# Self-attention and the context's keys and values in one stage, with scores leaving PSUM through one VectorE addition

## The chip, the cores and the metric

The kernel runs on one core of a Trainium2 chip. The core has five engines with queues of their own: TensorE (PE in the rows; its weight loads are listed apart as PEld), VectorE (DVE), ScalarE (ACT), GpSimd (POOL) and SyncE (SP), which here only starts transfers. Each engine works through its queue in order, and one engine waits for another by semaphores. The metric is the time of one execution in device microseconds (us). Lower is better.

## The reference, cut to what matters

```python
# x: 32 x 64 x 512, ctx: 32 x 64 x 512; 2048 tokens in all
def self_attention(x):                      # 32 heads of 16, 8 key/value heads
    qkv = einsum("bsh,oh->bso", x, w_qkv) + b_qkv
    q, k = rope(q), rope(k)                 # k, v repeated for 4 query heads each
    scores = einsum("bqhd,bkhd->bhqk", q, k) * SM_SCALE
    scores = where(causal, scores, finfo.min)
    return einsum("bsh,oh->bso", softmax(scores) @ v, w_dense) + b_dense

def cross_attention(x, ctx):                # 32 heads of 128, 8 key/value heads
    q, k, v = x @ Wq, ctx @ Wk, ctx @ Wv
    q, k = rope(q, pos), rope(k, pos)
    return softmax(where(mask, -1e9, q @ k.T / sqrt(128))) @ v @ Wo

x = x + self_attention(layernorm(x))
x = x + cross_attention(layernorm(x), ctx)
x = x + feed_forward(layernorm(x))          # silu(gate) * up, then down
```

## The kernel before

The 2048 tokens are 16 tiles of 128, or four groups of four tiles (512 columns). The stages run one behind the other: a set-up (loads, and splitting weights into a high and a low part), `self_attention`, `cross_keys_values`, `cross_attention` and `feed_forward`. Nearly every product is made of three matmuls (`split3`, L114 to L116: high by high, low by high, high by low), and a product of 512 contracted rows is twelve matmuls of 512 columns.

**`self_attention`** is a loop over groups. The loop body is written out as 16 slots, 5 to 20, each with the steps of one softmax unit (two tiles by four of the 32 heads; 512 columns of scores) and a few steps of the projections. The list `steps` holds (kind, number, 0 or 1), where 1 means that the step belongs to the next group, and every engine runs the same list in the same order, doing its own part of each step. So the order within a slot is the order in each engine's queue: `norm` (every second slot), `turn`, `fill`, `split_pT`, `pv`, `softmax`, `score`, `mask`, then rotation, transposes, normalisation and the projections. The slots that belong to the next group run once ahead of the loop, and the rest of the last group runs once behind it.

A unit passes these steps. `mask` makes four copies of the query per unit, each with the rows of one head kept: the high half on VectorE (L708, `qm_h`), the low half on ScalarE (L611, `qm_l`). `score` is 24 matmuls of 64 columns that contract 128 rows. `fill` (POOL) writes the large negative number, VectorE copies the scores over it where the causal mask allows (L717) and takes the maximum (L720), POOL subtracts it (L663), ScalarE takes the exponential (L616). `turn` transposes the probabilities four times on TensorE (L532), ScalarE copies them out of PSUM (L621, `pta_h`), and VectorE forms the low half (L724, `pta_l`). `pv` is 24 matmuls of 17 columns into two banks (`psO`) that two units share, and `norm` is VectorE's: two reciprocals (L733) and two products (L739, `ona`) out of those banks. The first unit of the next pair may write the banks when `norm` has read them.

A projection (`proj`, eight a group) is twelve matmuls into one of two banks `psQ`, two ScalarE copies that swap the halves (L599, L600), two terms on VectorE (L701, L703), an addition on POOL (L645), a high half on ScalarE (L607) and a low half on POOL (L652). The key is projected four times, once for each block of query rows, so that the scores can contract all rows.

**`cross_keys_values`** has four banks of its own. It loads 16 chunks of the key and value weights (256 KB each) once and splits them (ScalarE L892, VectorE L930). A group is then four transposed context tiles (`ct`), eight key products and eight value products. A key product is followed by two ScalarE half copies (L906, L907), the cosine term (VectorE L948), the sine term (POOL L880), their sum (VectorE L954), a high half (ScalarE L918) and a low half (VectorE L957, `k_out`), and is stored in DRAM; a value product is copied by ScalarE (L912) and stored.

The wait of `pv` for the banks that `norm` reads, on TensorE:

```python
                    if g == 0:

                        pe.wait_ge(s_on.sem, s_on.back(i, n // 2, 1))
```

Of the kernel before, what the change touches and what calls it, by code (L numbers as in the profile page):

```python
# [16 lines left out]
F32 = mybir.dt.float32  # L17
F32R = mybir.dt.float32r
F16 = mybir.dt.float16
I32 = mybir.dt.int32  # L20
# [98 lines left out]
def build(nc, io, out):  # L119
# [3 lines left out]
    with outer:  # L123
# [23 lines left out]
        vscr = nc.dram_tensor("v_scratch", (T, G * HD_X), F32, kind="Internal").ap()  # L147

        q_b = small[:, 0:4]
        k_b = small[:, 4:8]  # L150
        q_bs = small[:, 8:12]
        k_bs = small[:, 12:16]
        hmask = small[:, 16:24]
        iota = small[:, 24:28]
        v_b = small[:, 28:29]
# [5 lines left out]
        wqk_h = at("wqk_h", WR, [KT * 1024], F32R)  # L161
        wqk_l = at("wqk_l", WR + 16, [KT * 1024], F32R)
        wd_h = at("wd_h", XT, [KT * D], F32R)
        wd_l = at("wd_l", XT + 8, [KT * D], F32R)
        wv_h = at("wv_h", XT + 48, [KT * P], F32R)
        wv_l = at("wv_l", XT + 50, [KT * P], F32R)
        cos_a = at("cos_a", F0, [S], F32)
        sin_a = at("sin_a", F0 + 0.25, [S], F32)
        causal = at("causal", F0 + 0.5, [S], I32)
        bd_row = at("bd_row", F0 + 1.25, [D], F32)  # L170
        A0 = F0 + 3.25


        consts_in = Signal(nc, outer, "consts_in", step=16)

# [3 lines left out]
        with ExitStack() as ctx:  # L179
            NCH = 15  # L180
            RING = 8
            TABLE = (3, 5, 7, 9)
            stage = at("stage0", XT + 32, [RING * 512], F32)
            pos_i = at("pos_i", ER + 8, [T], I32)
            pos_f = at("pos_f", ER + 16, [T], F32)
            pos_n = at("pos_n", A0, [T], F32)
            onehot = at("onehot", XT + 16, [4 * 512], F32R)
            tab_h = at("tab_h", XT + 24, [1024], F32R)
            tab_l = at("tab_l", XT + 28, [1024], F32R)
            mask_i = at("mask_i", ER + 24, [T], I32)  # L190
# [20 lines left out]
            for k2 in range(2):  # L211
                chunks.append((tabv[:, 2 * k2:2 * k2 + 2, :], (2, 256), tab_h[:, k2 * 512:k2 * 512 + 512],
                               tab_l[:, k2 * 512:k2 * 512 + 512]))
            for k in range(KT):
                for h in range(2):
                    c = k * 1024 + h * 512
                    chunks.append((io["w_qkv"][k * P:(k + 1) * P, h * 512:(h + 1) * 512], None,
                                   wqk_h[:, c:c + 512], wqk_l[:, c:c + 512]))
            chunks.append((io["w_qkv"].rearrange("(k p) n -> p k n", p=P)[:, :, 1024:1152], (KT, P),
                           wv_h[:, :], wv_l[:, :]))  # L220
# [4 lines left out]
            st = lambda c: stage[:, (c % RING) * 512:(c % RING) * 512 + 512]  # L225

            @block.sync
            def _(sp):
                sp.dma_start(pos_i[:, :], io["pos"].partition_broadcast(P)).then_inc(pos_in.sem, 16)
                xv = io["x"].rearrange("(t p) d -> p t d", p=P)  # L230
                for c, (src, shape, hi, lo) in enumerate(chunks):
# [6 lines left out]
                    dst = st(c) if shape is None else st(c).rearrange("p (a b) -> p a b", a=shape[0])  # L238
                    sp.dma_start(dst, src).then_inc(w_in[c % RING].sem, 16)

            @block.scalar
            def _(act):
                act.dma_start(ident[:, :], io["ident"]).then_inc(consts_in.sem, 16)
                act.dma_start(small[:, 0:29], io["small"]).then_inc(consts_in.sem, 16)
# [7 lines left out]
                for c, (src, shape, hi, lo) in enumerate(chunks):  # L252
                    act.wait_ge(w_in[c % RING].sem, w_in[c % RING].at(0, c // RING))
                    nc.scalar.activation(hi, st(c), ACT.Copy).then_inc(w_hi.sem, 1)
                    if c in TABLE:
                        q = TABLE.index(c)
                        act.wait_ge(tabp.sem, tabp.at(0, 2 * q))
                        nc.scalar.activation(cosx[:, q * GT:(q + 1) * GT], psT[2 * (q % 2)][:, :], ACT.Copy).then_inc(cosd.sem, 1)
# [5 lines left out]
            def _(v):  # L264
# [15 lines left out]
                for c, (src, shape, hi, lo) in enumerate(chunks):  # L280
# [6 lines left out]
                    if c in TABLE:  # L287
# [4 lines left out]
                        nc.vector.tensor_copy(sinx[:, q * GT:(q + 1) * GT], psT[2 * (q % 2) + 1][:, :]).then_inc(sind.sem, 1)  # L292
# [6 lines left out]
                nc.vector.tensor_copy(ident_b[:, :], ident[:, :])  # L299
                nc.vector.tensor_scalar(mask_b[:, :], mask_i[:, :], 0.0, FILL_X, ALU.is_equal, ALU.mult).then_inc(sind.sem, 1)  # L300
# [24 lines left out]
        self_attention(nc, at, io, locals())  # L325
        cross_keys_values(nc, at, io, locals())
# [5 lines left out]
def self_attention(nc, at, io, m):  # L332

    WR, XT, ER, A0 = m["WR"], m["XT"], m["ER"], m["A0"]
    wqk_h, wqk_l, wd_h, wd_l, wv_h, wv_l = (m[n] for n in ("wqk_h", "wqk_l", "wd_h", "wd_l", "wv_h", "wv_l"))
    xr, mv, rstd, stats, ident = m["xr"], m["mv"], m["rstd"], m["stats"], m["ident"]
    xt_h = at("xta_h", XT + 16, [KT * GT], F32R)  # L340
    xt_l = at("xta_l", XT + 24, [KT * GT], F32R)
    ct_h = at("cta_h", XT + 32, [2 * KT * P], F32R)
    ct_l = at("cta_l", XT + 36, [2 * KT * P], F32R)

    on = at("ona", XT + 40, [GROUP * D], F32)

    r16 = {n: at(n, A0 + 4 * i, [4 * GT], F16) for i, n in enumerate(("qa_h", "qa_l", "ka_h", "ka_l"))}
    A1 = A0 + 16
    t1 = at("t1a", A1, [2 * GT], F32)
    sw = at("swa", A1 + 4, [2 * GT], F32)  # L350

    VW = HD_SELF + 1
    va_h = at("va_h", A1 + 8, [GROUP * G * VW], F16)
# [13 lines left out]
    with ExitStack() as ctx:  # L367
# [3 lines left out]
        def sig(name, per):  # L371
            return Signal(nc, ctx, name, per, base=4)
# [16 lines left out]
        block = ctx.enter_context(nc.Block())  # L389

        UNITS, FIRST = 16, 5
# [1383 lines left out]
```

## Time and profile before

| | us |
|---|---|
| median of 3 runs (2123.61 to 2124.62) | 2124.41 |
| the profiled execution | 2124.25 |
| its span (first to last instruction) | 2122.5 |
| set-up, 0 to 54 | 54 |
| self-attention, 54 to 541 | 487 |
| context's keys and values, 541 to 753 | 212 |
| everything behind | 1369.5 |

Busy over the whole span: TensorE 1833.2 us (86%), VectorE 1435.3 (68%), ScalarE 1135.7 (54%), POOL 688.5 (32%). The profile's times are those of one execution; "idle before" of a group is the time that its engine stood ahead of these instructions, with what ended it. Matmuls are pipelined, so the distance between starts says more than their durations.

### The profile page before, as it was taken

How to read it: one execution, taken by the hardware profiler on the slowest of the kernel's cores; microseconds unless marked ns; L12 is line 12 of the kernel's file. 1: busy time of each engine (PE TensorE's matmuls, PEld its weight loads, DVE VectorE, ACT ScalarE, POOL GpSimd, SP SyncE). 2: the span in 40 equal slices, each digit the busy share in tenths (PEclk: the TensorE clock that was granted, in tenths of full speed). 3: DMA queues.
4: the chain of work that ended last, by engine and by line, in shares of the span. 5: the costliest groups of instructions: out<-in, count | busy, mean ns of one | idle time of the engine just before them, and what ended most of it. 6: DMA issues, size and time to landing. Idle time of an engine off the chain costs nothing. (4 is left out here: it accounts for less than half of the span.)

```text
span 2122.5 us, 36664 instructions
## 1 busy us (share of the span) xinstructions
PE 1833.2 (86%) x12128; PEld 1372.0 (65%) x12128; DVE 1435.3 (68%) x2299; ACT 1135.7 (54%) x2779; POOL 688.5 (32%) x606
## 2 busy tenths in 40 slices
PE   3767676866799959999999999999999968999998
PEld 2556565655677747777777777777777744555555
DVE  6698887968544555556656566665566657878776
ACT  2556464645444436555556555565555536666664
POOL 0444343432022212222222222222222204666665
PEclk9768787875899979999999999999999979999999
DMA  6000000000432221111102011110110021111102
GB/s 201 1 2 1 2 1 1 2 1 2 139 116 105 89 87 40 31 40 40 40 10 62 17 44 35 40 40 30 40 40 20 11 80 31 41 50 40 40 0 80
DMA packets 80907, 89.56 MB, mean 42 GB/s; under 512 B 10800, under 2 KB 55984, under 8 KB 80688
## 3 DMA queue, kind: packets, MB, share of 16 engines
q1 hardware_dynamic: 75824, 86.85, 12.8%
q10 hardware_dynamic: 4992, 1.49, 0.3%
q8 instruction: 58, 0.95, 0.2%
q14 instruction: 33, 0.27, 0.0%
HBM read 67.34 MB, written 20.97 MB: 42 GB/s over the span
## 5 line engine op out<-in xcount | busy, mean ns | idle before, releaser
L1356 POOL TENSOR_TENSOR swx<-swx,sinx 128x512 f32<-128x512 f32 x128 | 165.7, 1295 | 276.2 <-ACT swx L1307 276.2
L114 PE MATMUL psX<-wo_h,ot_h 128*128 128x512 f32 x512 | 209.3, 409 | 38.1 <-DVE x_res L1417 38.1
L1324 ACT ACTIVATE pr_x<-psX,mx_x 128x64 f32<-128x64 f32 x512 | 152.7, 330 | 136.9 <-DVE mx_x L1397 136.6
L114 PE MATMUL psX<-xtx_h,wq_h 128*128 128x512 f32 x512 | 214.1, 418 | 3.9 <-issue 3.9
L1362 POOL TENSOR_TENSOR pr_x<-pr_x,rinv_x 128x512 f32<-128x512 f32 x64 | 66.9, 1046 | 455.8 <-DVE rinv_x L1403 455.8
L1315 ACT ACTIVATE q_h<-t1x 128x512 f16<-128x512 f32 x128 | 80.8, 631 | 238.0 <-DVE t1x L1385 238.0
L115 PE MATMUL psX<-xtx_l,wq_h 128*128 128x512 f32 x512 | 201.9, 394 | 0.0
L116 PE MATMUL psX<-xtx_h,wq_l 128*128 128x512 f32 x512 | 201.8, 394 | 0.0
L115 PE MATMUL psX<-wo_l,ot_h 128*128 128x512 f32 x512 | 200.3, 391 | 0.0
L116 PE MATMUL psX<-wo_h,ot_l 128*128 128x512 f32 x512 | 200.0, 391 | 0.0
L1591 PE MATMUL psF<-xtf_h,wgu 128*128 128x512 f16 x448 | 173.8, 388 | 7.2 <-issue 2.8
L1592 PE MATMUL psF<-xtf_l,wgu 128*128 128x512 f16 x448 | 172.8, 386 | 0.0
L1379 DVE TENSOR_TENSOR t1x<-psX,cosx 128x512 f32<-128x512 f32 x128 | 88.5, 692 | 104.3 <-ACT swx L1307 104.3
L708 DVE TENSOR_SCALAR qm_h<-qa_h,small 128x256 f16<-128x256 f16 x256 | 152.8, 711 | 0.0
L1391 DVE TENSOR_TENSOR q_l<-t1x,q_h 128x512 f16<-128x512 f32 x128 | 88.6, 693 | 89.3 <-ACT q_h L1315 89.3
L114 PEld LDWEIGHTS psX<-wo_h,ot_h 128*128 128x128 f32 x512 | 96.5, 188 | 78.6 <-DVE ot_l L1411 37.3
L1385 DVE TENSOR_TENSOR t1x<-t1x,swx 128x512 f32<-128x512 f32 x128 | 136.9, 1069 | 0.0
L1417 DVE TENSOR_TENSOR x_res<-psX,x_res 128x512 f32<-128x512 f32 x128 | 87.9, 686 | 66.9 <-PE psX L116 66.9
L663 POOL TENSOR_TENSOR pr_a<-pr_a,mx_a 128x512 f32<-128x512 f32 x64 | 66.8, 1044 | 200.0 <-DVE mx_a L720 200.0
L114 PEld LDWEIGHTS psX<-xtx_h,wq_h 128*128 128x128 f32 x512 | 97.5, 190 | 31.0 <-issue 14.5
L1324 ACT ACTIVATION_READ_ACCUMULATOR pr_x<-psX,mx_x 128x1 f32 x512 | 113.6, 222 | 0.0
L116 PEld LDWEIGHTS psX<-xtx_h,wq_l 128*128 128x128 f32 x512 | 97.1, 190 | 21.9
(201 smaller groups left out, 5248.1 us busy)
## 6 DMA issues: line engine op xcount, KB each, us to landing
v_scratch<-v_out SPq DMA_DIRECT2D x32, 256.0 KB, 2.2
k_scratch<-k_out SPq DMA_DIRECT2D x32, 256.0 KB, 2.5
stage_x<-in_wq SPq DMA_DIRECT2D x32, 256.0 KB, 2.7
k_x<-k_scratch SPq DMA_DIRECT2D x32, 256.0 KB, 3.3
v_x<-v_scratch SPq DMA_DIRECT2D x32, 256.0 KB, 3.4
stage_x<-in_wo SPq DMA_DIRECT2D x32, 256.0 KB, 2.8
x_res<-in_x SPq DMA_DIRECT2D x4, 1024.0 KB, 13.8
ctx_in<-in_ctx SPq DMA_DIRECT2D x16, 256.0 KB, 3.8
```

Of the source, the lines that this page charges most:

```text
L114: nc.tensor.matmul(out, wh, xh, start=first, stop=False)
L115: nc.tensor.matmul(out, wh, xl, start=False, stop=False)
L116: return nc.tensor.matmul(out, wl, xh, start=False, stop=last)
L708: mask_heads(lambda dst, src, h: nc.vector.tensor_scalar(dst, src, h, None, ALU.mult), "qa_h", qm_h, n).then_inc(s_qmh.sem, 1)
L1324: last = nc.scalar.activation(pr[:, o:o + S], psS[n][:, c * S:(c + 1) * S], ACT.Exp, bias=mx[:, n * 8 + c:n * 8 + c + 1], accum_out=sums[: ...
L1356: nc.gpsimd.tensor_tensor(sw[:, o:o + GT], sw[:, o:o + GT], sinx[:, c:c + GT], ALU.mult).then_inc(s_t2.sem, 1)
L1379: nc.vector.tensor_tensor(t1[:, o:o + GT], psQ[n % 2][:, :], cosx[:, c:c + GT], ALU.mult).then_inc(s_t1.sem, 1)
L1385: nc.vector.tensor_tensor(t1[:, o:o + GT], t1[:, o:o + GT], sw[:, o:o + GT], ALU.add).then_inc(s_r.sem, 1)
L1391: nc.vector.tensor_tensor(lo, t1[:, o:o + GT].rearrange("p (c q) -> p c q", q=S), hi, ALU.subtract).then_inc(s_rl.sem, 1)
L1417: nc.vector.tensor_tensor(xr(y), psY[n % 2][:, :], xr(y), ALU.add).then_inc(s_xr.sem, 1)
L1591: nc.tensor.matmul(bank[:, :], w[:, wc:wc + P], xt_h[:, c:c + GT], start=True, stop=False)
L1592: nc.tensor.matmul(bank[:, :], w[:, wc:wc + P], xt_l[:, c:c + GT], start=False, stop=True).then_inc(s_z.sem, 1)
```

## The change

`self_attention` and `cross_keys_values` become one function, `self_attention_and_keys_values`, with one loop over groups and 16 slots a turn.

- The key is projected once for all heads: five projections a group instead of eight. The rotated key (`k_compact`) goes to a scratch in DRAM and comes back in 16 small loads a group (`spread`), which repeat it for the rows of the query heads.
- The masked query copies are made once per projection (four on ScalarE, L768, and four on VectorE, L895), not per unit. The scores contract 64 rows. The causal mask is added by one more matmul of 512 columns (L659).
- Scores leave PSUM without a copy: VectorE takes the negated maximum from PSUM (L905) and adds it from PSUM (L908); ScalarE's exponential follows. POOL has no fill and no subtraction.
- The eight key and eight value products of the context and its four transposed tiles are steps in the same slots (`ck`, `cv`, `ct`; `krope` is the rest of a key product's rotation). All products share three banks `psQ`; the transposed probabilities have one bank instead of two.
- Rings shrink: probabilities 4 to 2, `pta` 4 to 2, normalised input 2 to 1.
- The key and value weights no longer stay: their 16 chunks are loaded and split in every group (`w`; ScalarE L791, low halves on POOL), through two raw buffers.
- The sum of a key's two terms moves from VectorE to POOL (`krope`). A projection's swap is four copies of 32 rows (L756) instead of two of 64.
- The tables of the context's rotation go through DRAM (512 columns a group), the set-up has 12 chunks instead of 15, and the statistics of the next normalisation are gathered partly ahead of the last group.

```diff
-        PROJ = (10, 11, 11, 13, 14, 15, 17, 18)
-        V, V_TURN = 9, 17
+        PROJ = (-5, -4, 0, 4, 8)
+        SPREAD = (-2, -1, 3, 7)
+        V, V32, V_TURN = -2, -1, 1
+        CT = (4, 4, 5, 5)
+        KEY = (6, 7, 9, 10, 13, 15, 18, 19)
+        VALUE = (5, 6, 7, 9, 13, 14, 15, 17)
+        SPLIT = (2, 2, 3, 3, 3, 4, 7, 8, 10, 10, 11, 11, 11, 12, 14, 16)
 ...
-            unit("norm", 4, 8, 2)
-            unit("turn", 1)
-            unit("fill", -1)
-            unit("split_pT", 2)
-            unit("pv", 2)
-            unit("softmax", 0)
-            if s == V_TURN:
-                steps.append(("v_turn", 0, 1))
-            unit("score", -1)
-            unit("mask", -2)
+            unit("softmax", 0)
+            unit("turn", 1)
+            put("krope", KEY, 1)
+            unit("pv", 2)
+            unit("norm", 4, 8, 2)
+            put("v_turn", (V_TURN,))
+            unit("score", -1)
+            put("rope", PROJ, 1)
+            put("rope_lo", PROJ, 2)
+            put("spread", SPREAD)
+            put("cv", VALUE)
+            for n in range(4):
+                put("lnT", LN_T, only=n)
+                put("ln", LN, only=n + 1)
+                put("ln_lo", LN_T, only=n)
+            unit("y", 17, 4)
+            unit("dense", 16, 4)
+            put("ln", LN, only=0)
+            put("w", SPLIT)
+            put("ct", CT)
+            put("ck", KEY)
+            put("cs", (4,))
+            put("v", (V,))
+            put("v32", (V32,))
+            put("proj", PROJ)
 ...
-        psQ, psS, psP, psO = ps[0:2], ps[2:4], ps[4:6], ps[6:8]
+        psQ, psS, psP, psO = ps[0:3], ps[3:5], ps[5], ps[6:8]
 ...
+                    cm = m["causal_b"][:, :].rearrange("p (c k) -> p c k", c=1).to_broadcast([P, 8, S])
+                    nc.tensor.matmul(psS[g][:, :], m["ident_b"][:, :], cm, start=True, stop=False)
 ...
-                    v.wait_ge(s_fill.sem, s_fill.at(i, n))
-                    cm = m["causal"][:, :].rearrange("p (c k) -> p c k", c=1).to_broadcast([P, 8, S])
-                    v3 = pr[:, o:o + 512].rearrange("p (c k) -> p c k", k=S)
-                    settle(v, m)
-                    nc.vector.copy_predicated(v3, cm, psS[n % 2][:, :].rearrange("p (c k) -> p c k", k=S)).then_inc(s_pred.sem, 1)
-                    v.wait_ge(s_pred.sem, s_pred.at(i, n))
-                    v.wait_ge(s_sub.sem, s_sub.back(i, n, 4))
-                    nc.vector.tensor_reduce(mx[:, (n % 4) * 8:(n % 4) * 8 + 8], v3, AX_X, ALU.max).then_inc(s_mx.sem, 1)
+                    top = mx[:, (n % 2) * 8:(n % 2) * 8 + 8]
+                    v.wait_ge(s_S.sem, s_S.at(i, n))
+                    v.wait_ge(s_sub.sem, s_sub.back(i, n, 2))
+                    nc.vector.tensor_reduce(top, p3, AX_X, ALU.max, negate=True).then_inc(s_mx.sem, 1)
+                    v.wait_ge(s_mx.sem, s_mx.at(i, n))
+                    v.wait_ge(s_T.sem, s_T.back(i, n, 2))
+                    nc.vector.tensor_tensor(pr[:, o:o + 512].rearrange("p (c k) -> p c k", k=S), p3,
+                                            top.rearrange("p (c k) -> p c k", k=1).to_broadcast([P, 8, S]),
+                                            ALU.add).then_inc(s_sub.sem, 1)
 ...
+                    for r in range(4):
+                        last = nc.scalar.activation(sw[32 * r:32 * r + 32, o:o + GT],
+                                                    bank[use][32 * (r ^ 1):32 * (r ^ 1) + 32, :], ACT.Copy)
+                    last.then_inc(s_sw.sem, 1)
 ...
+                        for h in range(HPG):
+                            last = nc.scalar.activation(head(qm_h, j, h), batches(t1[:, o:o + GT]), ACT.Copy,
+                                                        scale=m["hmask"][:, h:h + 1])
 ...
+                if kind == "w":
+                    act.wait_ge(w_in[n % 2].sem, w_in[n % 2].at(i, n // 2))
+                    if CHUNK[n][0] == "v":
+                        act.wait_ge(v_p.sem, v_p.at(i, 4 * CHUNK[n][1] - 1))
+                    else:
+                        act.wait_ge(k_p.sem, k_p.at(i, CHUNK[n][1] - 2))
+                    nc.scalar.activation(chunk_place(n)[0], raw_of(n), ACT.Copy).then_inc(w_hi.sem, 1)
 ...
+                    pool.wait_ge(w_hi.sem, w_hi.at(i, n))
+                    nc.gpsimd.tensor_tensor(lo, raw_of(n), hi.bitcast(F32), ALU.subtract).then_inc(w_lo.sem, 1)
+                    pool.wait_ge(k_t1.sem, k_t1.at(i, n))
+                    pool.wait_ge(k_t2.sem, k_t2.at(i, n))
+                    nc.gpsimd.tensor_tensor(kt1[:, o:o + GT], kt1[:, o:o + GT], ksw[:, o:o + GT], ALU.add).then_inc(k_r.sem, 1)
```

On VectorE, a slot with `norm` in it. Before, the loop's first slot with it (`ona` is the normalised output, `pta_l` the low half of the transposed probabilities, `mx_a` the maxima):

```order
L733 RECIPROCAL rinv_a<-psA 128x8 x2
L739 TENSOR_TENSOR ona<-psA,rinv_a 128x2x64 x2
L724 TENSOR_TENSOR pta_l<-psA,pta_h 128x512
L712 REGISTER_ALU
L717 COPY_PREDICATED pr_a<-causal,psA 128x512
L720 TENSOR_REDUCE mx_a<-pr_a 128x8
L708 TENSOR_SCALAR qm_h<-qa_h,small 128x4x64 x4
```

After, slot 8, from the cosine term (L953, `t1k`) of the key product that ends slot 7:

```order
L953 TENSOR_TENSOR t1k<-psA,csx 128x512
L903 REGISTER_ALU
L905 TENSOR_REDUCE mx_a<-psA 128x8
L908 TENSOR_TENSOR pr_a<-psA,mx_a 128x512
L914 TENSOR_TENSOR pta_l<-psA,pta_h 128x512
L957 SCALAR_TENSOR_TENSOR k_out<-t1k,k_out 128x512
L923 RECIPROCAL rinv_a<-psA 128x8 x2
L925 REGISTER_ALU
L929 TENSOR_TENSOR ona<-psA,rinv_a 128x2x64 x2
```

The normalisation stood first in its slot and now stands last of the steps named here.

On TensorE, the same slot after, from the end of the key product of slot 7 (`ctx_h` by `wkx_h`) to `pv`:

```order
L115 MATMUL psA<-ctx_l,wkx_h 128x512
L116 MATMUL psA<-ctx_h,wkx_l 128x512
L671 REGISTER_ALU
L675 MATMUL psA<-ident,pr_a 128x128 [waits a_pT_lo,a_exp]
L675 MATMUL psA<-ident,pr_a 128x128 x3
L684 REGISTER_ALU [waits a_pT_lo]
L114 MATMUL psA<-va_h,pta_h 128x17 [waits a_o_normal]
L115 MATMUL psA<-va_l,pta_h 128x17
```

And before, from the end of the v projection to `pv`:

```order
L115 MATMUL psA<-xta_l,wv_h 128x512
L116 MATMUL psA<-xta_h,wv_l 128x512
L532 MATMUL psA<-ident,pr_a 128x128 [waits a_pT_lo,a_exp]
L532 MATMUL psA<-ident,pr_a 128x128 x3
L542 REGISTER_ALU [waits a_pT_lo]
L114 MATMUL psA<-va_h,pta_h 128x17 [waits a_o_normal]
```

TensorE's order and its waits (`a_o_normal` is the signal of `norm`) are alike; ahead of them stands a product of another stage.

On ScalarE, from slot 11 into slot 12 after (`wvx_h` and `wkx_h` are weight chunks, `swa` the swapped projection, `pr_a` the probabilities):

```order
L791 ACTIVATE wvx_h<-w_raw 128x512 [waits v_psum,k_w_in0]
L791 ACTIVATE wvx_h<-w_raw 128x512 [waits v_psum,k_w_in1]
L785 ISA
L791 ACTIVATE wkx_h<-w_raw 128x512 [waits k_psum,k_w_in0]
L752 REGISTER_ALU
L756 ACTIVATE swa<-psA 32x512 [waits a_roped,a_proj_psum]
L756 ACTIVATE swa<-psA 32x512 x3
L773 REGISTER_ALU
L774 ACTIVATE pr_a<-pr_a 128x512 [waits a_less_max]
L779 ACTIVATE pta_h<-psA 128x512 [waits a_o_psum,a_pT_psum]
```

Three weight chunks and four swap copies now stand ahead of the exponential of slot 12.

## Rows read from the trace of the kernel before

**Rows 1.** Windows by stage: length, busy us (count) by engine, granted PEclk, DMA share, GB/s.
```profile
54.00:541.00 487.00, 345.79 (x4096) 281.86 (x4096) 394.20 (x728) 253.59 (x517) 193.85 (x209) 0.76 0.01 1
541.00:753.00 212.00, 189.08 (x832) 155.52 (x832) 105.44 (x146) 93.48 (x162) 41.31 (x32) 0.95 0.35 119
62.00:67.00 5.00, 4.80 (x11) 3.84 (x12) 0.06 (x1) 0.00 (x0) 0.00 (x0) 0.50 0.02 3
```

**Rows 2.** Timeline, VectorE: start us, us, engine, line, op; normalisations, and `va_l` one turn apart.
```profile
54.26 1.00 DVE L676 TENSOR_SCALAR xna<-x_res,mv,rstd 128x512 f32<-128x512 f32 x2 [1.72 <-issue]
...
316.38 0.69 DVE L691 TENSOR_TENSOR va_l<-psA,va_h 128x512 f16<-128x512 f32 x1 [2.31 <-ACT va_h L594]
...
435.79 0.69 DVE L691 TENSOR_TENSOR va_l<-psA,va_h 128x512 f16<-128x512 f32 x1 [2.31 <-ACT va_h L594]
...
753.14 1.00 DVE L1040 TENSOR_SCALAR xn_x<-x_res,mv,rstd 128x512 f32<-128x512 f32 x2 [4.49 <-PEq L777]
```

**Rows 3.** Timeline, TensorE: matmuls of 512 columns, one pair at either clock.
```profile
62.76 0.63 PE L115 MATMUL psA<-xta_l,wv_h 128*128 128x512 f32 x1
63.19 0.63 PE L116 MATMUL psA<-xta_h,wv_l 128*128 128x512 f32 x1
...
300.42 0.39 PE L114 MATMUL psA<-xta_h,wqk_h 128*128 128x512 f32 x1
300.64 0.39 PE L115 MATMUL psA<-xta_l,wqk_h 128*128 128x512 f32 x1
```

**Rows 4.** Timeline, TensorE, one slot: first transposes, first pv, first score, what follows.
```profile
334.03 0.60 PE L532 MATMUL psA<-ident,pr_a 128*128 128x128 f32 x4
334.56 0.19 PE L114 MATMUL psA<-va_h,pta_h 64*128 64x17 f16 x2
...
334.96 0.20 PE L114 MATMUL psA<-ka_h,qm_h 128*128 128x64 f16 x1
...
335.67 0.63 PE L559 MATMUL psA<-ident,ona 128*128 128x128 f32 x4
```

**Rows 5.** Groups by line, 54 to 753: busy us, mean ns | idle before, what ended it.
```profile
L114 PEld LDWEIGHTS psA<-va_h,pta_h 64*128 64x128 f16 x512 | 21.6, 96 | 80.6 <-DVE pta_l L724 64.7 <-DVE ona L739 12.1 <-issue 3.9
...
L708 DVE TENSOR_SCALAR qm_h<-qa_h,small 128x256 f16<-128x256 f16 x256 | 152.8, 711 | 0.0
L611 ACT ACTIVATE qm_l<-qa_l,small 128x256 f16<-128x256 f16 x256 | 108.3, 494 | 0.1
```

**Rows 6.** Groups by line, 54 to 753: steps that the changed kernel also has.
```profile
L720 DVE TENSOR_REDUCE mx_a<-pr_a 128x8 f32<-128x512 f32 x64 | 43.9, 686 | 2.7
...
L645 POOL TENSOR_TENSOR t1a<-t1a,swa 128x512 f32<-128x512 f32 x32 | 41.1, 1284 | 67.1 <-DVE swa L703 67.1
L616 ACT ACTIVATE pr_a<-pr_a 128x512 f32<-128x512 f32 x64 | 40.2, 629 | 92.3 <-POOL pr_a L663 92.3
...
L621 ACT ACTIVATE pta_h<-psA 128x512 f16<-128x512 f32 x64 | 37.7, 589 | 27.4 <-PE psA L532 26.9
...
L957 DVE SCALAR_TENSOR_TENSOR k_out<-t1k,k_out 128x512 f16<-128x512 f32 x32 | 22.2, 693 | 23.0 <-ACT k_out L918 23.0
...
L906 ACT ACTIVATE swk<-psK 64x512 f32<-64x512 f32 x32 | 19.1, 596 | 23.5 <-PE psK L116 23.1
```

**Rows 7.** Timeline: a `norm` and a low half on VectorE; the pv that follows on TensorE.
```profile
302.23 0.27 DVE L733 RECIPROCAL rinv_a<-psA 128x8 f32<-128x8 f32 x2
302.54 0.49 DVE L739 TENSOR_TENSOR ona<-psA,rinv_a 128x128 f32<-128x128 f32 x2
...
312.02 0.68 DVE L724 TENSOR_TENSOR pta_l<-psA,pta_h 128x512 f16<-128x512 f32 x1
...
312.76 0.21 PE L114 MATMUL psA<-va_h,pta_h 64*128 64x17 f16 x2 [4.81 <-DVE pta_l L724]
```

**Rows 8.** One line: count, duration ns as min/median/max, first and last start.
```profile
L954 DVE TENSOR_TENSOR t1k<-t1k,swk x32: 683/1376/1509, 571.9 to 746.6; 128x512 f32<-128x512 f32 x32
```

**Rows 9.** DMA issues of the page: count, KB each, us from issue to landing.
```profile
stage_x<-in_wq SPq DMA_DIRECT2D x32, 256.0 KB, 2.7
```

More of the change, by code:

```diff
@@ L224, in build, with st @@
             assert len(chunks) == NCH
-            st = lambda c: stage[:, (c % RING) * 512:(c % RING) * 512 + 512]
+            def st(c):
+                flat, shape = stage[:, (c % RING) * 512:(c % RING) * 512 + 512], chunks[c][1]
+                return flat if shape is None else flat.rearrange("p (a b) -> p a b", a=shape[0])
             @block.sync
@@ L438, in readers, with program @@
         def readers(kind, n):
[L439 removed]
+            return {"lnT": (s_xl, n), "v": (s_v32, n), "v_turn": (s_vl, n), "proj": (s_t1, n), "dense": (s_cl, n),
+                    "y": (s_xr, n), "ct": (x_cl, n), "ck": (k_t1, n), "cv": (v_s, n)}[kind]
         class Products:
             def __init__(self, i):
[L445 to L446 removed]
+                self.turn, self.run = i, turn_steps(i)
             def __getitem__(self, use):
[L449 removed]
+                return psQ[uses.index(use) % 3]
             def last_reads(self, use):
[L452 to L460 removed]
+                n, turn = uses.index(use) - 3, self.turn
+                while n >= 0 and uses[n] not in self.run:
+                    n -= 3
+                if n < 0:
+                    n, turn = max(k for k in range(len(uses)) if k % 3 == n % 3), turn - 1
+                kind, event, ahead = uses[n]
+                signal, event = readers(kind, event)
+                return signal.sem, signal.at(turn + ahead, event)
+        def program(eng, step, before_last=lambda: None):
             def turn(i):
@@ L481, in _ @@
         @block.tensor
         def _(pe):
-            start(pe, s_xp, s_vp, s_vt, s_qp, s_S, s_T, s_O, s_cp, s_Y)
+            start(pe, s_xp, s_vp, s_vt, s_qp, s_S, s_T, s_O, s_cp, s_Y, x_cp, k_p, v_p)
             def step(i, kind, n, bank, use):
-                if kind in ("lnT", "v", "v_turn", "proj", "dense", "y"):
-                    for read, value in bank.last_reads(use):
-                        pe.wait_ge(read, value)
+                if kind in USES:
+                    pe.wait_ge(*bank.last_reads(use))
@@ L491, in step @@
                     for k in range(KT):
[L492 to L493 removed]
+                        last = nc.tensor.transpose(bank[use][:, k * P:(k + 1) * P], xn[:, k * P:(k + 1) * P], ident[:, :])
                     last.then_inc(s_xp.sem, 1)
@@ L996 @@
+            program(v, step, early)
+            v.wait_ge(s_st.sem, s_st.at(GROUPS - 1, 3))
+            for t in range(TILES - GROUP, TILES):
+                norm.aggregate(v, t)
+            norm.vector(v)
 class Rstd:
```

731 lines of the change are left out of this document (334 added, 397 removed).

## The prediction

> **What bounds the kernel now.** I read the stages first, then the stage that the change rebuilds, then one slot of it. The first normalisation of self-attention runs at 54.26 and that of cross-attention at 753.14 [rows 2], so self-attention and the context's keys and values together last 698.9 us. Everything behind 753 is untouched. In the self-attention window TensorE is busy 346 of 487 us and granted 0.76 of its clock; in the context window it is busy 189 of 212 us at 0.95 [rows 1]. The first is bound by hand-overs between engines, the second by TensorE. One turn of the self-attention loop (four tiles, 16 units) takes 435.79 - 316.38 = 119.4 us [rows 2]; of the rest of the stage only its start and end differ. The context's period is about a quarter of its 212 us, 51 us, since its first part splits weights. Where does TensorE wait in a slot? In its own queue the product with the values (pv) is what waits, 80.6 us over 64 slots, 64.7 of it for the low half of the transposed probabilities and only 12.1 for the normalised output (ona) [rows 5].
>
> **What TensorE has to do after.** Matmuls of 512 columns follow each other 0.22 to 0.23 apart at full clock and 0.43 apart at half [rows 3], so a product of twelve is 2.72 or 5.1. At full clock four transposes take 0.53, pv 0.40, a unit's scores 0.71 [rows 4]. A turn after has 26 products (5 projections, v, 4 dense, 8 key and 8 value products): 26 x 2.72 = 70.7. Sixteen slots of transposes, pv, scores and the new mask matmul of 512 columns (never seen; as a 512-column matmul 0.23) are 16 x 1.87 = 29.9. Thirteen further groups of transposes are 6.9. Sum 107.5 at full clock, against 119.4 + 51 = 170 that the two periods take before. So with perfect overlap much could be gained. The removed work is real: three projections a turn go, and of the masked copies, 64 a group on VectorE and as many on ScalarE (152.8 and 108.3 us in all [rows 5]), 16 a group are left on either engine, of 512 columns each. But it lies mostly beside TensorE's waits, and what counts is which wait ends last.
>
> The scores now contract 64 rows. Bounds: 0.71 as now, or near pv's 0.40, whose 24 matmuls contract 64 rows each [rows 4]. I take 0.71, since pv alternates between the two halves of the rows and all 24 of one unit here use the same half. The Trainium skill, page "TensorEngine Tiling (Array Packing)", section Key Properties, says that matmuls on different tiles of the array run in parallel; by that rule pairs on different halves would halve the scores, and the sum would be 16 x 0.35 = 6 us a turn lower. No run here shows it for scores.
>
> **The step that costs.** PV of an even slot overwrites the banks that the normalisation of the same slot reads, and waits for it; that was so before. Before, VectorE did that normalisation as the first work of its slot. After, it stands behind the maximum, the addition, the low half of the transposed probabilities and the low half of a key product (k_out). Scores and all products of the slot are queued behind pv on TensorE. And VectorE begins the slot only after the cosine term of the key product that closed the slot before, which itself waits for ScalarE's two half copies. So, counted from the end of that product: drain 0.2; two half copies 2 x 0.6 [rows 6]; cosine term 0.69 (as the low half of k_out); maximum 0.69; addition 0.69 (from PSUM; never seen, bounds 0.6 to 0.75 by the neighbours in rows 6; 0.69 is nearest); exponential 0.63; copy of the transposed probabilities 0.59 [rows 6]; its low half 0.68 [rows 7]; low half of the keys 0.69 [rows 6]; normalisation 0.80, from 302.23 to 303.03 [rows 7]. Sum 6.9. TensorE does only the transposes (0.53) in that time, so it stands for about 6.3. That is the plain case, in slots 8, 10, 16 and 18. (Before, the pv of rows 7 began 0.06 after its last release: nothing of VectorE's slot lay between.)
>
> Four even slots are longer, walked the same way, from the end of the last product to the normalisation: slot 6, 10.1 (the rotation of the last projection: four copies of 32 rows 2.4, two VectorE terms 1.5, an addition on POOL 1.28 [rows 6], four masked copies 2.2, then three more copies on ScalarE and three low halves on VectorE, against 5.6 of TensorE's work in slot 5); slot 12, 10.6 (the third weight chunk of a run has to wait until POOL has read the first, 1.2, and for its load, 0.5 + 2.7 [rows 9], and stands with four copies of 32 rows ahead of the exponential in ScalarE's queue); slot 14, 9.2 (four masked copies behind POOL's addition); slot 20, 9.6 (again a third chunk). The copies of 32 rows have no row; bounds 0.3 and 0.6: a copy of 64 rows takes 0.596 where one of 128 takes 0.589 [rows 6], so columns set it and I take 0.6. Eight waits: 4 x 6.8 + 39.5 - 8 x 0.53 = 62 us a turn. Three other waits, where a transposed tile waits for its bank or a dense product for its low half (slots 9, 10, 17), I put at 7.
>
> Behind a wait the clock is low: from 62 to 67 us, when TensorE starts again after the first normalisations, the granted clock is 0.50 [rows 1]. Half clock for pv, scores, mask and five matmuls costs 1.0 + 5 x 0.2 = 2.0 a wait, 16 a turn. It could cost nothing, or much more: if the new stage ran at the 0.76 of the old one, 107.5 would become 141, 17 more a turn than I take.
>
> A turn: 107.5 + 62 + 7 + 16 = 193 (192.5), where the two periods before take 170.
>
> **Start and end.** The set-up splits 12 chunks instead of 15, 3 x 0.6 = 1.8 sooner. The stage then needs: normalisations and transposes until the first product 8 us (54.26 to 62.2), the key projection at half clock 5.1, its copies 2.4, rotation 1.4 and 1.3, high half 0.6, low half on POOL 1.2, a store to DRAM 3.2 and four loads of copies 5.3 (from the 2.7 of a 256 KB load [rows 9] and 0.5 an issue): 28.5, and some 1 of gaps. Then come slots 16 to 20, about 8.3 each in this chain: 71.2 in all ahead of the loop. The last group has slots 5 to 20 without the work of a next one: 0.8 of a turn, 154, with the final statistics and the table load. The sum is 71.2 + 3 x 193 + 154 = 804, against 698.9: +105.3, less 1.8, +103.5. In general the difference is 71.2 + 3.8 T - 700.7 for a turn T; it is nought at T = 166. The profiled execution took 2124.25 (span 2122.5 and 1.75 around it), the median of the runs is 2124.41: the same. So 2124.25 + 103.5 = **2228 us**.
>
> **At nothing**: 48 more weight loads (256 KB each), 16 small loads for the keys a group and the tables' way through DRAM, since SP has little else to do and the loop is long; of the weights only the third of a run is late (counted above). The tables come back while the last group still computes. VectorE's part of the rotation is replaced by POOL's, and nothing else waits for POOL in plain slots.
>
> One thing is outside this sum. Where VectorE and POOL both work from SBUF, VectorE's addition L954 takes 0.683 at best and 1.376 in the median [rows 8]. POOL has some 52 us of work a turn after. The Trainium skill, page "SBUF — State Buffer", section "Who interferes with whom", says that a VectorE instruction with two SBUF inputs and a GpSimd instruction reading SBUF exclude each other; the trace agrees with that for L954. By that rule the 28 such instructions of a turn (masked low halves, low halves of keys, sine terms), each meeting POOL in about 27% of the time, would add 28 x 0.27 x 0.69 = 5 us a turn, an estimate, and the sum would be 20 higher.
>
> **Rivals.**
> A, most of the waits are hidden. VectorE gets to its even slot before the closing product has ended (a product's copies overlap the next front, or the three product banks let ScalarE run ahead), so that a wait is 3 and not 8 and the clock holds. T = 107.5 + 24 + 7 + 3.5 = 142: 2124 - 90 = 2034, its own range 1990 to 2110. For: three banks instead of two; before, waits per slot are 80.6 / 64 = 1.3 us [rows 5]. Against: the normalisation's place in VectorE's order, which nothing but that order sets.
> B, every slot is as long as its busiest engine (TensorE mostly): T = 114, 2124 - 196 = 1928. For: the steps of a turn, each by its row in rows 4 to 7, sum to about 86 on VectorE, 77 on ScalarE and 52 on POOL, below TensorE's 108. Against: it needs no in-order wait at all.
> C, slower still: the clock stays at 0.76 and POOL holds VectorE. T = 193 + 17 and more, 2290 and up.
> D, the gain and the waits cancel: T of 164.5 to 167.
>
> **How the numbers follow.** My forecast 0.63 (own range 2140 to 2300), C beyond 2300 0.04, D 0.05, A 0.22, B 0.06. The forecast lies on the slower side, as C does: 0.67. Faster 0.28. The range leaves out B and the lower quarter of A (0.06 + 0.06) and C above (0.04): 2020 to 2300. A difference of 0.2%, about 4 us, is what a measurement of this kernel can tell from no change.
>
> **What would show it.** Right: in the profile after, idle time of TensorE's pv weight loads released by the normalised output (ona), some 250 us in the stage instead of 12; a loop period near 193; a granted clock in the stage below 0.9; eight gaps of 6 to 10 us in a turn, all in even slots. Wrong: a period near 142 with gaps of 3, or pv released by the low half of the probabilities as before. If the period is 193 but the gaps stand before products (a bank or a weight chunk), the sum was right by luck. If the scores take 0.4, the part on 64 rows was wrong.

## The result and the profile after

The changed kernel takes 2307.36 us in the median (2305.38 to 2309.46, 4 runs), the kernel before on the same chip 2124.51 us: a ratio of 1.0859, 95% interval 1.084 to 1.0878. It is slower by 183 us. The forecast was 2228 us, slower by 103.5, with a range of 2020 to 2300: the direction was right, and the size was too small by 80 us, just outside the range.

The stage first. The timeline of the kernel after, VectorE's first normalisation of self-attention and of cross-attention, and ScalarE's `va_h` one loop turn apart (columns as in [rows 2]):

```profile
52.30 0.55 DVE L862 TENSOR_SCALAR xna<-x_res,mv,rstd 128x512 f32<-128x512 f32 x1 [2.01 <-issue]
...
287.32 0.59 ACT L750 ACTIVATE va_h<-psA 128x512 f16<-128x512 f32 x1
...
498.95 0.59 ACT L750 ACTIVATE va_h<-psA 128x512 f16<-128x512 f32 x1
...
937.16 1.00 DVE L1016 TENSOR_SCALAR xn_x<-x_res,mv,rstd 128x512 f32<-128x512 f32 x2 [8.10 <-PEq L376]
```

The stage lasts 937.16 - 52.30 = 884.9 us, where it was 698.9 [rows 2]; the set-up is 2.0 shorter, and what lies behind is as long as before (1369.0 against 1369.4). So 186.0 - 2.0 - 0.3 = 183.7, the difference of the two spans (2306.2 and 2122.5). A turn takes 211.6 us; the two periods before took about 170, and the forecast said 193.

What TensorE waited for in this one turn (line that waited, releaser, total us, times, longest):

```profile
PE psA L114 <- DVE ona L929: 64.4, 8, 12.4
PE psA L114 <- ACT v_out L812: 3.5, 1, 3.5
PE psA L631 <- DVE xna L862: 1.8, 2, 0.9
PE psA L675 <- issue: 1.6, 1, 1.6
PE psA L675 <- DVE pta_l L914: 0.4, 1, 0.4
PE psA L114 <- DVE t1a L887: 0.3, 1, 0.3
```

And the windows of that turn, of the time right behind one wait (slot 10: pv, mask, scores and the start of the next work), and of the like in slot 18 (columns as in [rows 1]):

```profile
391.60:603.20 211.60, 139.60 (x1214) 108.65 (x1213) 81.33 (x148) 74.34 (x131) 53.41 (x42) 0.77 0.17 54
...
411.80:416.93 5.13, 4.24 (x58) 3.29 (x58) 3.65 (x6) 0.60 (x1) 0.55 (x1) 0.50 0.14 51
...
511.40:515.80 4.40, 4.40 (x54) 3.46 (x55) 2.56 (x4) 0.00 (x0) 0.00 (x0) 0.50 0.00 0
```

The waits sum to 72.0, and 211.6 - 72.0 is the 139.6 that TensorE is busy. In the whole stage the matmuls of pv wait 242.2 us for the normalised output. Their weight loads, which the trace lists apart (`PEld`), wait 181.5 us for it, where they waited 12.1 before [rows 5]:

```profile
L114 PE MATMUL psA<-va_h,pta_h 64*128 64x17 f16 x512 | 27.7, 174 | 242.2 <-DVE ona L929 242.2
L114 PEld LDWEIGHTS psA<-va_h,pta_h 64*128 64x128 f16 x512 | 22.0, 97 | 255.5 <-DVE ona L929 181.5 <-issue 50.1 <-DVE pta_l L914 23.8
```

One release, step by step, in slot 10. The timelines of TensorE, ScalarE and VectorE from the end of a key product to pv:

```profile
404.55 0.63 PE L116 MATMUL psA<-ctx_h,wkx_l 128*128 128x512 f32 x1
...
405.21 0.59 ACT L802 ACTIVATE swk<-psA 64x512 f32<-64x512 f32 x1 [4.61 <-PE psA L116]
405.82 0.59 ACT L803 ACTIVATE swk<-psA 64x512 f32<-64x512 f32 x1
...
406.44 0.69 DVE L953 TENSOR_TENSOR t1k<-psA,csx 128x512 f32<-128x512 f32 x1 [4.54 <-ACT swk L803]
407.05 0.68 DVE L905 TENSOR_REDUCE mx_a<-psA 128x8 f32<-128x512 f32 x1
407.76 0.69 DVE L908 TENSOR_TENSOR pr_a<-psA,mx_a 128x512 f32<-128x512 f32 x1
...
408.49 0.63 ACT L774 ACTIVATE pr_a<-pr_a 128x512 f32<-128x512 f32 x1 [2.08 <-DVE pr_a L908]
409.02 0.58 ACT L779 ACTIVATE pta_h<-psA 128x512 f16<-128x512 f32 x1
...
409.63 0.69 DVE L914 TENSOR_TENSOR pta_l<-psA,pta_h 128x512 f16<-128x512 f32 x1 [1.18 <-ACT pta_h L779]
410.24 0.70 DVE L957 SCALAR_TENSOR_TENSOR k_out<-t1k,k_out 128x512 f16<-128x512 f32 x1
410.86 0.27 DVE L923 RECIPROCAL rinv_a<-psA 128x8 f32<-128x8 f32 x2
411.17 0.49 DVE L929 TENSOR_TENSOR ona<-psA,rinv_a 128x128 f32<-128x128 f32 x2
...
411.80 0.21 PE L114 MATMUL psA<-va_h,pta_h 64*128 64x17 f16 x2 [6.16 <-DVE ona L929]
```

This is the chain that the prediction added up, link by link. The reader sees that nothing in it is slow: no step takes more than 0.7 us, and each starts when the one before it has ended, on its own engine or on another. From the first half copy to pv it is 6.6 us, of which TensorE works 0.4.

### The profile page after: what moved, and what is told of

Same layout as the page of the kernel before. It is cut to its first block and busy times, and to the rows that moved or that the text cites. A ratio compares the mean times of both kernels' runs of the same rounds, so it can differ in the third digit from the quotient of the medians.

```text
span 2306.2 us, 35821 instructions
## 1 busy us (share of the span) xinstructions
PE 1863.1 (81%) x12048; PEld 1373.6 (60%) x12048; DVE 1265.3 (55%) x2033; ACT 1086.9 (47%) x2620; POOL 667.4 (29%) x534
## 3 DMA queue, kind: packets, MB, share of 16 engines
q8 instruction: 62, 1.02, 0.2%
## 5 line engine op out<-in xcount | busy, mean ns | idle before, releaser
L114 PE MATMUL psA<-va_h,pta_h 64*128 64x17 f16 x512 | 27.7, 174 | 242.2 <-DVE ona L929 242.2
L114 PEld LDWEIGHTS psA<-va_h,pta_h 64*128 64x128 f16 x512 | 22.0, 97 | 255.5 <-DVE ona L929 181.5
L1568 PE MATMUL psF<-xtf_l,wgu 128*128 128x512 f16 x448 | 172.8, 386 | 0.0
L914 DVE TENSOR_TENSOR pta_l<-psA,pta_h 128x512 f16<-128x512 f32 x64 | 44.3, 692 | 193.7 <-ACT pta_h L779 193.7
L953 DVE TENSOR_TENSOR t1k<-psA,csx 128x512 f32<-128x512 f32 x32 | 22.1, 691 | 177.4 <-ACT swk L803 177.4
```

Source lines behind the costliest of these rows:

```text
L114: nc.tensor.matmul(out, wh, xh, start=first, stop=False)
L1568: nc.tensor.matmul(bank[:, :], w[:, wc:wc + P], xt_l[:, c:c + GT], start=False, stop=True).then_inc(s_z.sem, 1)
```

## Experiments

Each time is that of one execution unless an interval is given. The kernel before took 2125.75 us beside the first four runs, 2125.28 beside the next four, 2125.79 beside the run with scores on alternating halves.

**The normalisation at the head of its slot.**

```diff
+            unit("norm", 4, 8, 2)
             unit("softmax", 0)
             unit("turn", 1)
             put("krope", KEY, 1)
             unit("pv", 2)
-            unit("norm", 4, 8, 2)
```

> The changed kernel with one step moved: the normalisation goes to the head of its slot, ahead of the maximum, as it stood before the change. Theory of the order (the normalisation's place makes TensorE's pv wait): what is left of the plain chain is drain 0.2, half copies 1.2, cosine term 0.69 and the normalisation 0.8, less 0.53 of transposes, 2.4 us; eight waits of 2 to 4 us instead of 64.4 a turn, some of the clock back, a turn near 160 instead of 211.6, so about 2110 us. Rival (the wait only moves: VectorE and ScalarE are late in any order, and pv then waits as long for the low half of the probabilities): a turn of 205 or more, 2285 us and up.

Measured: 2205.27 us, a turn of 187.9. TensorE's waits of one turn:

```profile
PE psA L114 <- DVE ona L929: 31.0, 8, 8.6
PE psA L675 <- DVE pta_l L914: 5.2, 2, 4.8
PE psA L631 <- DVE xna L862: 4.3, 2, 3.4
PE psA L114 <- ACT v_out L812: 3.5, 1, 3.5
PE psA L659 <- DMA ka<-k_self_scratch: 3.5, 1, 3.5
```

The eight waits halve, from 64.4 to 31.0, and 102 us go. In slots 8 and 10 they are the 2.4 us that the shortened chain gives; the other six lie between 0.6 and 8.6. But the turn is 28 us longer than expected: TensorE is busy 138.5 us, as in the changed kernel (139.6), at a granted clock of 0.81. Waits for other things come out (18 us a turn instead of 7.6), so that a turn still has nine waits of 2.9 us or more, as many as in the changed kernel (eight of pv and one of 3.5 for `v_out`). The same number of waits, 41 us in all instead of 68, left TensorE's own work as slow.

The two waits of 2.4 us were not alike. The windows from pv on, in slot 8 and in slot 10, where a key product at half clock (0.52) stands ahead of the transposes:

```profile
531.60:536.00 4.40, 4.36 (x61) 3.53 (x62) 3.18 (x5) 2.15 (x4) 2.05 (x2) 1.00 0.45 155
554.70:559.10 4.40, 3.46 (x53) 2.54 (x53) 3.18 (x6) 2.23 (x4) 2.46 (x2) 0.53 0.00 0
```

**The normalisation one slot sooner.**

```diff
-            unit("norm", 4, 8, 2)
+            put("norm", range(3, 19, 2))
```

> The changed kernel with the normalisation one slot sooner (the odd slot ahead of the pv that waits for it, behind that slot's low half of the probabilities). Theory of the order: pv no longer waits for the normalised output at all; a turn of 107.5 at full clock plus some 10 for the clock and 15 to 25 of other waits, 130 to 145, so 2000 to 2055 us. Rival (the wait only moves): a turn above 200, 2265 us and up, with the same idle time ahead of pv or of a product, under another name.

Measured: 2141.22 us, a turn of 172.8. The largest waits of one turn:

```profile
PE psA L659 <- DMA ka<-k_self_scratch: 9.8, 1, 9.8
PE psA L631 <- DVE xna L862: 8.6, 2, 6.4
PE psA L675 <- DVE pta_l L914: 7.5, 4, 4.8
PE psA L114 <- ACT v_out L812: 6.1, 2, 3.5
...
PE psA L114 <- DVE ona L929: 0.6, 1, 0.6
```

The wait for the normalised output is gone (0.6), and 166 of the 183 us with it. That one line is most of the slowdown. The rival is not wholly wrong: other waits now sum to 43 us a turn, where they were 7.6, which is why 2000 to 2055 was not reached.

**The weight chunks spread.**

```diff
-        SPLIT = (2, 2, 3, 3, 3, 4, 7, 8, 10, 10, 11, 11, 11, 12, 14, 16)
+        SPLIT = (2, 2, 3, 3, 4, 4, 7, 8, 10, 10, 11, 11, 12, 13, 14, 16)
```

> The changed kernel with the weight chunks spread so that no slot has three (the fifth goes from slot 19 to 20, the thirteenth and fourteenth one slot on). If the third chunk's load and ScalarE's place behind it make the waits of slots 12 and 20 long (9.8 and 12.4 us), they come down to 7 to 9, 5 to 7 us a turn, about 2285 us. If the copies of the projections alone do it, nothing changes: 2307 us.

Measured: 2264.14 us, a turn of 198.2. The eight waits of one turn:

```profile
PE psA L114 <- DVE ona L929: 54.2, 8, 9.3
```

The waits of slots 12 and 20 fall from 9.8 and 12.4 to 5.2 and 8.2 us, and the eight together from 64.4 to 54.2. So three chunks in one slot made these two waits long. Spreading them was worth twice the expected 22 us: 10.2 of the 13.4 us that a turn lost are waits, the rest is TensorE's own work (136.0 instead of 139.6 a turn).

**Useless matmuls in the waits.** 24 in each, and then as many as each wait holds:

```diff
                     if g == 0:
+                        pe.wait_ge(s_sub.sem, s_sub.at(i, n + 1))
+                        full = m["causal_b"][:, :].rearrange("p (c k) -> p c k", c=1).to_broadcast([P, 8, S])
+                        for _ in range(24):
+                            nc.tensor.matmul(psS[1][:, :], m["ident_b"][:, :], full, start=True, stop=True)
                         pe.wait_ge(s_on.sem, s_on.back(i, n // 2, 1))
```

> The changed kernel with 24 useless matmuls of 512 columns on TensorE between the transposes and the waiting pv of each even slot (into the score bank that the next mask matmul starts anew). If the half clock behind each wait comes from TensorE having stood idle, pv, scores, mask and the first product behind the wait run at full clock: about 3 us less in each of eight slots, 24 a turn, 2215 us, with the waits' ends unmoved. If the clock does not depend on that, nothing is gained, and where the useless matmuls run at half clock (24 x 0.43 = 10.3 us) they reach beyond the shorter waits of 6 to 7 us: some 4 us more in five slots of a turn, 2380 us.

Measured: 2258.56 us, a turn of 201.4. The windows behind the waits of slot 18 (1.2 us of idle time left behind the useless matmuls) and of slot 20 (6.8 left):

```profile
492.40:496.80 4.40, 4.34 (x61) 3.53 (x62) 2.65 (x4) 0.00 (x0) 0.00 (x0) 1.00 0.00 0
520.70:525.10 4.40, 4.37 (x54) 3.44 (x55) 0.00 (x0) 0.00 (x0) 0.38 (x1) 0.50 0.43 123
```

In slot 18 the granted clock is 1.00 where the kernel after has 0.50 in the window shown above; in slot 20 it stays at 0.50. More work on TensorE makes the kernel 49 us faster.

> The changed kernel with useless matmuls in all eight waits of a turn, as many as each wait held in the run with 24 (24 in four slots, 32, 36, 40 and 48 in slots 6, 14, 12 and 20). Theory of the clock (what TensorE did just ahead decides: after standing idle for 3 us or more it is granted half the clock, after a pause of 1.6 us or less the whole): mask 0.32, scores 0.80 and the first product 2.8 behind all eight waits, 8 x 3.3 = 26 us a turn less than 211.6, about 2210 us. Rival (the clock is given by the mean load of the stage, and the long waits keep it low): the three longest waits stay at half clock, as in the run with 24, 2255 us.

Measured: 2251.03 us, a turn of 195.7 at a mean clock of 0.95. The window of the turn, and what is left of pv's waits behind the filling:

```profile
474.72:670.39 195.67, 176.96 (x1464) 120.68 (x1464) 81.24 (x149) 74.41 (x130) 53.52 (x42) 0.95 0.18 59
...
PE psA L114 <- DVE ona L932: 10.8, 8, 2.4
```

Now pv and mask run at full clock behind all eight waits and the scores behind six of them (0.80; 0.94 and 1.02 behind two), and TensorE's own work of a turn, without the filling and without its waits, is 195.7 - 66.4 (filling and waits ahead of pv) - 7.8 (other waits) = 121.5 us instead of 139.6. Filling and waits ahead of pv are as long as the waits were (66.4 against 64.4). The direction holds; the size does not reach the expected 26 us: 16 came back. Four first products behind a wait still take 4.2 to 4.4 us, though pv ahead of them ran at full clock. Why is open.

**The kernel before with its normalisation late.**

```diff
-            unit("norm", 4, 8, 2)
             unit("turn", 1)
 ...
             unit("softmax", 0)
+            unit("norm", 4, 8, 2)
```

> The kernel before the change with one step moved: the normalisation behind the low half, the masked copy of the scores and the maximum of its slot, as the change has it. Theory of the order: pv of each even slot waits some 2.1 us longer (0.68 + 0.73 + 0.69), 32 slots, and the clock falls with it: 67 us or more, 2190 to 2230 us, with TensorE's idle time on the normalised output going from 12 to 60 us or more. Rival (the order is harmless where a slot has slack): 2124 us.

Measured: 2124.08 us, no change. TensorE's waits in the self-attention stage, this kernel and then the kernel before:

```profile
PE psA L114 <- DVE ona L739: 52.6, 24, 4.7
PE psA L114 <- DVE pta_l L724: 24.8, 10, 4.8
PE psA L532 <- ACT pr_a L616: 20.8, 14, 4.0
```

```profile
PE psA L114 <- DVE pta_l L724: 63.3, 36, 4.9
PE psA L532 <- ACT pr_a L616: 32.2, 26, 4.0
```

Here the rival wins. The wait for the normalised output appears (52.6 us), and the waits for the low half and the exponential shrink by about as much (63.3 + 32.2 = 95.5 before, 52.6 + 24.8 + 20.8 = 98.2 after). So the order alone is not the cause. My reading, which no run tests by itself: in the kernel before, TensorE waits for the end of VectorE's slot in any case; in the changed kernel the slot of VectorE begins only behind the key product that ends the slot before (in slot 10 its cosine term stood idle for 4.54 us first), and the late normalisation holds up the products that VectorE is to wait for next.

**Three and four moves.** To the sooner normalisation and the spread chunks:

```diff
-        SPREAD = (-2, -1, 3, 7)
+        SPREAD = (-3, -1, 3, 7)
```

> The changed kernel with the normalisation one slot sooner, no slot with three weight chunks, and the first key copies' transfers one slot sooner on SP (they stood behind a store that waits for VectorE; scores waited 9.8 us a turn for them). If each of these is a wait of its own: a turn of 172.8 less 9.8 and its clock 3, less some 5 for the chunks, 155, about 2080 us, below the kernel before. If VectorE is simply late, the waits reappear ahead of other steps: 2130 us.

Measured: 2085.63 us, a turn of 152.1, as the first theory said. And the masked copies of ScalarE behind its other work (`rope_hi` is ScalarE's part of `rope` for the queries):

```diff
             put("v32", (V32,))
+            put("rope_hi", PROJ, 1)
             put("proj", PROJ)
 ...
-                if kind == "rope":
+                if kind == ("rope_hi" if n else "rope"):
                     o, j = (n == 0) * GT, n - 1
                     act.wait_ge(s_r.sem, s_r.at(i, n))
```

> As the run with three moves, and ScalarE makes the four masked copies of a rotated query behind its other work of the slot instead of ahead of the value product's copy (a key product waited 3.5 us for the bank that this copy frees, another product 2.6). If that order is what holds the banks: 6 us and some clock less a turn, about 2050 us. If the masked copies are then late for the scores: 2080 us or more, with waits for the low halves of the masked query.

Measured: 2037.15 us, a turn of 139.0. The windows of one turn of these two runs:

```profile
396.80:548.90 152.10, 124.94 (x1212) 97.02 (x1212) 83.63 (x150) 73.93 (x130) 54.40 (x42) 0.90 0.23 75
```

```profile
375.30:514.30 139.00, 118.79 (x1212) 92.96 (x1212) 84.58 (x149) 74.11 (x131) 54.56 (x42) 0.95 0.25 83
```

VectorE, ScalarE and POOL are as busy as after the change or a little more (85, 74 and 55 against 81, 74 and 53 a turn); TensorE's own time falls from 139.6 to 118.8 for the same matmuls (1214 and 1212 in the windows), at a granted clock of 0.95 instead of 0.77, and its waits from 72 to 20. Nothing was computed less.

**Five moves**, with VectorE's low halves of the masked query behind the normalisations:

```diff
-            put("rope_lo", PROJ, 2)
             put("spread", SPREAD)
 ...
                 put("ln_lo", LN_T, only=n)
+            put("rope_lo", PROJ, 2)
             unit("y", 17, 4)
```

> As the run with four moves, and VectorE makes the low halves of the masked query behind the normalisations of the next group's tiles instead of ahead of them (a transpose waited 6.8 us for the one buffer of normalised input, the largest wait left in a turn of 139). If that order is the cause: 6 us and the half clock behind it, 2 to 3, less a turn, near 2005 us. If the low halves are then late for the scores, the wait for them (4.8 us in slot 15) grows by as much: 2037 us or more.

Measured in 5 executions: 2032.59 us (2031.34 to 2036.62), ratio to the kernel before 0.9582, 95% interval 0.9569 to 0.9595. The wait in question went from 8.9 to 6.3 us a turn and no further, and the turn is not shorter (139.9 against 139.0), so the expected 2005 was wrong and the fifth move is not shown to gain anything. This version is faster than both kernels: the change is worth 4.2% once its steps stand in another order.

**Scores on alternating halves.**

```diff
                         for b in range(2):
+                            rows = slice(b * 64, (b + 1) * 64)
 ...
-                                last = split3(nc, psS[g][:, COL(t, hp, b):COL(t, hp, b) + S],
+                                last = split3(nc, psS[b][:, COL(t, hp, b):COL(t, hp, b) + S],
```

> The run with four moves, with the 24 score matmuls of a unit alternating between the two halves of the rows, each half into a bank of its own as pv does it (half of the scores are those of other heads and half of a unit's scores are left out, so the output is not the reference's; the mask goes to both banks, and TensorE waits for both, which costs time of its own). What counts is the time of the 24 matmuls in the trace, 0.80 us at full clock when all stay on one half. If matmuls on different halves overlap: 0.40 to 0.45. If 64 rows cost as much as 128 wherever they lie: 0.80.

The same alternation with both halves writing one bank gave no time, since nothing would order their writes. So here each half has a bank of its own. Measured: 2118.86 us for the whole, with the extra wait. The first score matmul and the first one behind the 24, in this kernel and then in the kernel after, both at full clock:

```profile
443.33 0.21 PE L114 MATMUL psA<-ka,qm_h 64*128 64x64 f16 x2
...
443.79 0.50 PE L114 MATMUL psA<-wd_h,cta_h 128*128 128x512 f32 x1
```

```profile
423.44 0.20 PE L114 MATMUL psA<-ka,qm_h 64*128 64x64 f16 x1
...
424.25 0.50 PE L114 MATMUL psA<-xta_h,wqk_h 128*128 128x512 f32 x1
```

0.46 us against 0.81. Matmuls on different halves of the rows, each half with its own bank, start in pairs and overlap; the two banks were not tried without the alternation. The 64-row scores as the change has them, all on one half, cost no less than scores of 128 rows (0.71 in [rows 4]). The Trainium skill, page "TensorEngine Tiling (Array Packing)", section Key Properties, says that different tiles of the array can run in parallel. This run agrees: 0.46 us against 0.81.

## Why the prediction was right and where it was wrong

**Right: the step that costs.** The place, the mechanism and the length. Eight waits of pv for the normalised output in the even slots: forecast 62 us a turn, measured 64.4; by slot, less the 0.53 of transposes, 9.6, 6.3, 6.3, 10.1, 8.7, 6.3, 6.3 and 9.1 for slots 6 to 20, measured 8.1, 6.2, 6.2, 9.8, 8.6, 6.7, 6.4 and 12.4. The plain slots are met to 0.4; that the sum comes so near is in part luck, since slot 6 was put 1.5 too long and slot 20 3.3 too short. The other waits: forecast 7, measured 7.6. That the order makes them was shown by moving one line (166 of 183 us). That the order alone does not make them was shown by the kernel before, where the same move cost nothing; that it needs VectorE's slot to begin behind a product is argued from the chain of slot 10.

**Wrong: the term for the clock.** "Half clock for pv, scores, mask and five matmuls costs 1.0 + 5 x 0.2 = 2.0 a wait, 16 a turn." This is the step that failed. TensorE was busy 139.6 us a turn, where 107.5 + 16 = 123.5 was said; the term measured 32:

- Pv, mask and scores behind a wait took 2.36 us instead of 1.52, 6.7 a turn, a little less than said.
- The half clock did not end after five matmuls. The first product behind a wait took 4.1 to 5.3 us, 4.74 in the mean, against 2.72: 2.0 and not 1.0 more, 16.1 a turn. In slots 10 and 12 all twelve matmuls ran at a granted clock of 0.50.
- A key product took 5.3 behind the wait of slot 9 (3.5 us for `v_out`), 2.6 more; the forecast had a clock term for the eight waits of pv alone.
- About 3 us are not the clock: mask and scores at full clock took 0.32 and 0.80 where 0.23 and 0.71 were taken. The remaining 4 us lie in transposes next to the waits and in products that took 2.8 to 3.1 at full clock.

The prediction had the right number in its hands: "if the new stage ran at the 0.76 of the old one, 107.5 would become 141". The turn ran at 0.77, and TensorE was busy 139.6. I put this outside the range, into rival C with a chance of 4%, though the only row of a whole stage bound by hand-overs was the 0.76 of the old one. The filling runs show that it is the clock: with TensorE kept busy, 16 us a turn came back without a wait made shorter.

**The sum.** Three turns: 3 x 211.6 = 634.8 instead of 579, +56. The start, from the first normalisation to the loop, 78.1 instead of 71.2, +7 (slot 5 of the last loop turn begins at 553.6 in the trace, so the loop at 553.6 - 2 x 211.6 = 130.4). The last group, from 765.2 to 937.2, 172.0 instead of 154, +18, most of it the same error as in the turn, since both hold the same waits and clock (0.81 of a turn, 0.8 said). Together +81, and the set-up and the stages behind are 0.5 shorter than said: the 80 us by which the forecast was short.

**Costs put at nothing.** The weights loaded in every group were not free beyond what was counted. The forecast had the third chunk of a run at 3.8 and 2.8 us more in slots 12 and 20, 6.6 a turn; spreading the chunks gave 13.4 a turn, 43 us in all, three quarters of it from the waits. The key's small loads were free in the changed kernel, behind the long waits, and cost 9.8 us a turn as soon as these were gone.

**VectorE against POOL.** The Trainium skill, page "SBUF — State Buffer", section "Who interferes with whom", says that a VectorE instruction with two SBUF inputs and a GpSimd instruction that reads SBUF exclude each other, and the prediction estimated from it 5 us a turn, 20 in the sum. That did not come, and the rule is not refuted by it, since the two hardly met. The low halves of the keys (L957) took 0.681 to 0.700 throughout. Of the 64 masked low halves (L895) 60 ran while POOL stood still and took 0.74; the other four, in the start and in the last group, ran beside POOL's split of a weight chunk and took 1.04 to 1.77, about 3 us more in all. Two of the four and, behind them, two that ran alone (four alone would take 3.0 us), and POOL's two instructions:

```profile
107.78 4.77 DVE L895 SCALAR_TENSOR_TENSOR qm_l<-t1a,small,qm_h 128x512 f16<-128x512 f32 x4
...
107.73 2.94 POOL L839 TENSOR_TENSOR wvx_l<-w_raw,wvx_h 128x512 fp32r<-128x512 f32 x2 [4.19 <-ACT wvx_h L791]
```

The overlap of 27% was my estimate, and it was wrong.

**The rivals.** A (a turn of 142, 2034 us) comes near the kernel with four moves in number, 139.0 and 2037, but not in its working: A had waits of 3 us for the normalised output in every even slot, and there that wait is gone (0.6 us a turn) and 20 us of others are left. That is luck. The argument against A, that only the order of steps sets the normalisation's place, was the right one. B (114) is out of reach of all runs. C (a turn of 193 + 17, 2290 us and up) is what came, 211.6 and 2307, by the first of its two reasons, the clock; the second, POOL holding VectorE, is worth 3 us. D did not come.

## What to carry to other kernels

When two stages are merged into one in-order program, the sums of busy time say what could be gained; what is gained is decided by the longest chain from the end of one engine's last step in a slot back to its first wait in the next. Walk that chain step by step before the merge, and move what another engine waits for (here a normalisation of 0.8 us) ahead of what nobody waits for. And price a wait of TensorE with the clock behind it: here each cost 6 to 12 us, and some 3 us more (0.8 + 2.0) in the work that followed.

## What was not expected of the hardware

Useless matmuls made a kernel faster by 49 and 56 us; the granted clock of a turn, the filling included, went from 0.77 to 0.89 and 0.95. Eight waits of 0.6 to 8.6 us and 18 us of others left TensorE's work of a turn nearly as slow (138.5 us at 0.81) as eight of 6 to 12 (139.6 at 0.77), with nine waits of 2.9 us or more in either turn; only with most waits gone did it fall (129.5, 124.9 and 118.8 us in the runs with one, three and four moves). And a copy of 32 rows on ScalarE took as long as one of 64 or 128: 0.588 us in the mean of 80 (L756), 0.593 for 64 rows (L802), 0.585 for 128 (L779).
